# Stacking the parts of q and k by SBUF-to-SBUF transfers in a two-layer attention kernel

### Which function is being tuned?

```python
qkv = x @ qkv_w.T                      # x: (4, 1024, 256) after a layer norm
q, k, v = jnp.split(qkv, 3, axis=-1)   # 16 heads of 16 features
scores = jnp.einsum('bhqd,bhkd->bhqk', q, kh) / jnp.sqrt(jnp.float32(D))
scores = jnp.where(allowed_pos[None, None], scores, NEG)
scores = jnp.where(causal[None, None], -jnp.inf, scores)
p = jax.nn.softmax(scores, axis=-1)
out = jnp.einsum('bhqk,bhkd->bhqd', p, vh)
```

### Which lines change?

The blocks of parts go from `parts` to QS and KS directly, with six transfers a block, one for each slot, instead of one to DRAM and four back. The max rows go from `mrow` to QS with one transfer instead of two. HI now waits for the stacking of the block two before, and `stacked` counts by parity of the block instead of by half. In the plan, STACK takes 2.5 us after LO, and SPILL is gone.

```diff
@@ tile_ops
-            op("act", "HI", hf, i, 0.5, (eng, "QKV", hf, i), ("sp", "SPILL", *two_before))
+            op("act", "HI", hf, i, 0.5, (eng, "QKV", hf, i), ("sp", "STACK", *two_before))
...
-            op("sp", "SPILL", hf, i, 2.5, ("dve", "LO", hf, i))
-            op("sp", "STACK", hf, i, 2.2, ("sp", "SPILL", hf, i))
+            op("sp", "STACK", hf, i, 2.5, ("dve", "LO", hf, i))
@@ sync engine
-                    def max_rows(g, spilled_n, rows):
-
-                        sp.dma_start(scr["mrow"][g], mrow[:]).then_inc(m_spilled, 16)
-                        sp.wait_ge(m_spilled, 16 * spilled_n)
-                        sp.dma_start(QS[MAX_ROW:MAX_ROW + 2, g * G:(g + 1) * G, :],
-                                     scr["mrow"][g].rearrange("(s h i) q -> s h (i q)", s=2, h=G)).then_inc(rows, 16)
+                    def max_rows(g, rows):
+
+                        sp.dma_start(QS[MAX_ROW:MAX_ROW + 2, g * G:(g + 1) * G, :], mrow[:]).then_inc(rows, 16)
...
-                        elif name == "SPILL":
+                        elif name == "STACK":
+
+                            x, f = i // 2, i % 2
+                            dst, slots = ((QS, Q_SLOTS), (KS, K_SLOTS))[x]
                             sp.wait_ge(parts_ready, lo_made["LO", t, i] + 1)
-                            sp.dma_start(scr["parts"][n].rearrange("s p t -> p s t"), parts[:, n % 2, :, :]).then_inc(spilled[n % 2], 16)
-                        elif name == "STACK":
-
-                            x, f = i // 2, i % 2
-                            dst, runs = ((QS, Q_RUNS), (KS, K_RUNS))[x]
-                            sp.wait_ge(spilled[n % 2], 16 * (n // 2 + 1))
-                            for slot, part, run in runs:
-                                sp.dma_start(dst[slot * DH:(slot + run) * DH, f * 8:(f + 1) * 8, t * HALF:(t + 1) * HALF],
-                                             scr["parts"][n, part:part + run].rearrange("s (r h) t -> (s r) h t", r=DH)).then_inc(stacked[t], 16)
+                            for slot, part in enumerate(slots):
+                                sp.dma_start(dst[slot * DH:(slot + 1) * DH, f * 8:(f + 1) * 8, t * HALF:(t + 1) * HALF],
+                                             parts[:, n % 2, part, :]).then_inc(stacked[n % 2], 16)
@@ tensor engine, MAX
-                            for done in stacked[0:1 if MAX_TILES[i][2] < 4 else 2]:
-                                pe.wait_ge(done, 16 * 2 * (len(Q_RUNS) + len(K_RUNS)))
+                            for done in stacked:
+                                pe.wait_ge(done, 16 * (2 if MAX_TILES[i][2] < 4 else 4) * len(Q_SLOTS))
@@ scalar engine, HI
-                                act.wait_ge(spilled[n % 2], 16 * (n // 2))
+                                act.wait_ge(stacked[n % 2], 16 * len(Q_SLOTS) * (n // 2))
```

More of the change, by code:

```diff
@@ L58 @@
 K_SLOTS = (0, 1, 1, 2, 0, 0)
-Q_RUNS = ((0, 0, 2), (2, 0, 1), (3, 0, 1), (4, 1, 2))
-K_RUNS = ((0, 0, 2), (2, 1, 2), (4, 0, 1), (5, 0, 1))
 ONE_PAIR = float(np.array([0x3F803F80], np.uint32).view(np.float32)[0])
@@ L635, in layers @@
         mx_ready, mx_free, ms_ready, mt_ready, mrow_ready = (sem(n) for n in ("mx_ready", "mx_free", "ms_ready", "mt_ready", "mrow_ready"))
-        m_spilled, m_rows = sem("m_spilled"), sem("m_rows")
+        m_rows = sem("m_rows")
         sT_ready, exp_done, pv_done, o_evac, ot_ready, on_done = (sem(n) for n in ("sT_ready", "exp_done", "pv_done", "o_evac", "ot_ready", "on_done"))
@@ L646, in layers @@
         hi_ready, rest_ready, mid_ready, parts_ready = (sem(n) for n in ("hi_ready", "rest_ready", "mid_ready", "parts_ready"))
-        spilled, stacked = [sem("spilled0"), sem("spilled1")], [sem("stacked0"), sem("stacked1")]
+        stacked = [sem("stacked0"), sem("stacked1")]
         vec = sem("vec")
@@ L797, in region @@
             hi_made, rest_made, mid_made, lo_made = nth("act", "HI"), nth("dve", "RE"), nth("act", "MI"), nth("dve", "LO")
-            stored_n, spilled_n = nth("sp", "STORE"), nth("sp", "SPILL")
+            stored_n = nth("sp", "STORE")
             LT = {"LT1": "LN1", "LT2": "SAO", "LT3": "CO0"}
@@ L872, in _ @@
                         sp.dma_start(VW1[:].rearrange("p c n -> p (c n)"), scr["VW1"][b, :, :]).then_inc(ld_vw1, 16)
-                    def max_rows(g, spilled_n, rows):
-                        sp.dma_start(scr["mrow"][g], mrow[:]).then_inc(m_spilled, 16)
-                        sp.wait_ge(m_spilled, 16 * spilled_n)
-                        sp.dma_start(QS[MAX_ROW:MAX_ROW + 2, g * G:(g + 1) * G, :],
-                                     scr["mrow"][g].rearrange("(s h i) q -> s h (i q)", s=2, h=G)).then_inc(rows, 16)
+                    def max_rows(g, rows):
+                        sp.dma_start(QS[MAX_ROW:MAX_ROW + 2, g * G:(g + 1) * G, :], mrow[:]).then_inc(rows, 16)
                     for g in groups[1:]:
                         sp.wait_ge(mrow_ready, g)
-                        max_rows(g, g, m_rows)
+                        max_rows(g, m_rows)
                     if self_phase:
@@ L898, in _ @@
                             sp.dma_start(xin[:, t % 2, :], a["x"][nb, t * P:(t + 1) * P, :]).then_inc(xin_ld[t % 2], 16)
-                        elif name == "SPILL":
-                            sp.wait_ge(parts_ready, lo_made["LO", t, i] + 1)
-                            sp.dma_start(scr["parts"][n].rearrange("s p t -> p s t"), parts[:, n % 2, :, :]).then_inc(spilled[n % 2], 16)
                         elif name == "STACK":
                             x, f = i // 2, i % 2
-                            dst, runs = ((QS, Q_RUNS), (KS, K_RUNS))[x]
-                            sp.wait_ge(spilled[n % 2], 16 * (n // 2 + 1))
-                            for slot, part, run in runs:
-                                sp.dma_start(dst[slot * DH:(slot + run) * DH, f * 8:(f + 1) * 8, t * HALF:(t + 1) * HALF],
-                                             scr["parts"][n, part:part + run].rearrange("s (r h) t -> (s r) h t", r=DH)).then_inc(stacked[t], 16)
+                            dst, slots = ((QS, Q_SLOTS), (KS, K_SLOTS))[x]
+                            sp.wait_ge(parts_ready, lo_made["LO", t, i] + 1)
+                            for slot, part in enumerate(slots):
+                                sp.dma_start(dst[slot * DH:(slot + 1) * DH, f * 8:(f + 1) * 8, t * HALF:(t + 1) * HALF],
+                                             parts[:, n % 2, part, :]).then_inc(stacked[n % 2], 16)
                         elif name == "STORE":
@@ L917, in _ @@
                                 sp.wait_ge(keep_in, 16 * 3)
-                            max_rows(0, n, m_rows)
+                            max_rows(0, m_rows)
                             sp.wait_ge(m_rows, 16 * n)
@@ L923, in _ @@
                         for done in stacked:
-                            sp.wait_ge(done, 16 * 2 * (len(Q_RUNS) + len(K_RUNS)))
+                            sp.wait_ge(done, 16 * 4 * len(Q_SLOTS))
                 @block.gpsimd
@@ L1175, in _ @@
                             if g:
-                                act.wait_ge(m_spilled, 16 * g)
+                                act.wait_ge(m_rows, 16 * g)
                             act.activation(mrow[:], tr_ps[0:2 * G * TT, :].bitcast(BF16)[:, 0:P], ACT.Copy).then_inc(mrow_ready, 1)
@@ L1259, in _ @@
                             if self_phase:
-                                act.wait_ge(m_spilled, 16 * (NG - 1))
+                                act.wait_ge(m_rows, 16 * (NG - 1))
                             o, free = tp_have(act, s, t, i)
@@ L1421, in program @@
         "VW1": nc.dram_tensor("scr_VW1", (B, P, NCH * D), F32, kind="Internal").ap(),
-        "mrow": nc.dram_tensor("scr_mrow", (NG, 2 * G * TT, P), BF16, kind="Internal").ap(),
         "zero": nc.dram_tensor("scr_zero", (2, H * S), BF16, kind="Internal").ap(),
-        "parts": nc.dram_tensor("scr_parts", (8, PARTS, P, HALF), BF16, kind="Internal").ap(),
     }
```

### What did one profiled run look like?

One profiled execution on the slowest core, in us unless ns is written; L12 is line 12 of the kernel. 1 busy time (PEld: TensorE's weight loads), 2 busy tenths in 40 slices (PEclk: granted clock), 3 DMA queues, 4 the chain that ended last, 5 costly groups with the idle time before them and its releaser, 6 DMA issues. The chain is left out here.

```text
span 1916.0 us, 28878 instructions
## 1 busy us (share of the span) xinstructions
PE 1668.4 (87%) x9738; PEld 1118.3 (58%) x9738; DVE 1034.5 (54%) x2072; ACT 957.3 (50%) x2807; POOL 253.7 (13%) x441
## 2 busy tenths in 40 slices
PE   7766599789999799779998799789998899889986
PEld 5553144367887534358886433368886533478875
DVE  4554577175555477176555386176555575345543
ACT  3524056565543256566543256566543266555542
POOL 2011010031111110121111200131110200111111
PEclk9877599899999799899999799899999899889997
DMA  6346420040410110050400200050400300000000
GB/s 214 165 171 136 76 97 2 12 105 8 86 23 6 61 57 2 14 111 1 101 8 9 101 15 3 13 111 1 102 7 9 113 2 3 2 1 1 7 9 9
DMA packets 64439, 94.45 MB, mean 49 GB/s; under 512 B 8215, under 2 KB 58444, under 8 KB 61436
## 3 DMA queue, kind: packets, MB, share of 16 engines
q1 hardware_dynamic: 64294, 92.55, 18.1%
HBM read 59.64 MB, written 32.83 MB: 48 GB/s over the span
## 5 line engine op out<-in xcount | busy, mean ns | idle before, releaser
L1294 DVE TENSOR_REDUCE mxp<-bank 128x1 f32<-128x512 f32 (+3 forms) x608 | 379.1, 659 | 175.2 <-PE bank L975 136.0
L1170 ACT ACTIVATE U<-bank 128x512 f32<-128x512 f32 (+3 forms) x768 | 323.3, 495 | 203.9 <-PE bank L1003 150.7
L1238 ACT ACTIVATE prob<-bank,neg 128x77 f32<-128x77 f32 x1024 | 248.4, 342 | 132.4 <-DVE neg L1381 130.1
L973 PE MATMUL bank<-KS,QS 128*128 128x512 bf16 (+3 forms) x768 | 234.6, 350 | 64.2 <-DMA KS<-scr_parts 35.6
L1000 PE MATMUL bank<-QS,KS 128*128 128x512 bf16 (+3 forms) x768 | 211.3, 334 | 43.3 <-issue 16.9
L1247 ACT COPY probT<-bank 128x512 f32<-128x512 f32 (+1 forms) x192 | 97.9, 521 | 221.3 <-PE bank L1105 220.3
L973 PEld LDWEIGHTS bank<-KS,QS 128*128 128x128 bf16 x768 | 76.6, 102 | 223.3 <-DVE mxp L1294 130.2
L1343 DVE TENSOR_TENSOR cur<-bank,cur 128x256 f32<-128x256 f32 x128 | 54.2, 423 | 269.1 <-PE bank L1055 268.8
L942 POOL TENSOR_SCALAR norms<-norms 128x1 f32<-128x1 f32 x120 | 29.0, 242 | 1262.2 <-DVE norms L1339 1261.6
L1381 DVE TENSOR_REDUCE neg<-bank 128x4 f32<-128x308 f32 x256 | 120.9, 474 | 91.0 <-PE bank L1055 87.9
L1014 PE MATMUL bank<-U,V 128*17 128x512 f32 (+3 forms) x1536 | 160.4, 491 | 0.0
(11 more groups left out here) (169 smaller groups left out, 2475.5 us busy)
## 6 DMA issues: line engine op xcount, KB each, us to landing
scr_parts<-U SPq DMA_DIRECT2D x32, 384.0 KB, 2.8
QS<-scr_parts SPq DMA_DIRECT2D x32, 256.0 KB, 5.2
KS<-scr_parts SPq DMA_DIRECT2D x32, 256.0 KB, 4.9
cur<-in_x SPq DMA_DIRECT2D x5, 1024.0 KB, 5.9
scr_VW<-c_VW SPq DMA_DIRECT2D x4, 1280.0 KB
VW<-scr_VW SPq DMA_DIRECT2D x4, 1280.0 KB, 13.1
scr_A<-c_A SPq DMA_DIRECT2D x4, 1232.0 KB
A<-scr_A SPq DMA_DIRECT2D x4, 1232.0 KB
```

The source lines that it names most:

```text
L973: last = pe.matmul(o[:, c:c + w], QS[:, h, i * P:(i + 1) * P], KS[:, h, k0:k0 + w], start=True, stop=not diag)
L1170: act.activation(probs[:, k % 2, hd, n0:HALF], sT_ps[n % 3][:, n0:HALF], ACT.Exp).then_inc(exp_done, 1)
L1238: last = act.activation(prob[k][:, h * M:(h + 1) * M], sc_ps[i][:, r * M:(r + 1) * M], ACT.Exp, bias=neg16[:, k, h:h + 1])
L1294: return dve.reduce_max(mxp[:, part, hd:hd + per, i], o[:, 0:per * w].rearrange("p (h n) -> p h n", h=per), AX.X)
```

### How fast was the old version?

| | us |
|---|---|
| median of 3 runs | 1914.28 (1908.76 to 1925.21) |
| span of the profiled execution | 1916.0 |
| PE busy | 1668.4 (87%) |
| DVE busy | 1034.5 (54%) |
| ACT busy | 957.3 (50%) |
| POOL busy | 253.7 (13%) |

### Did it help?

The edit cost 0.94% of the run time.

The changed kernel takes 1935.77 us in the median of 6 runs (1932.2 to 1937.28), the kernel before 1914.53 us beside it (1908.76 to 1925.21). The ratio is 1.0094, with a 95% interval of 1.0071 to 1.0117: slower by about 18 us by that ratio, with the two medians 21 us apart.

The account below looks back on a forecast made before the run. The prediction took the preamble's stacking path as bare, with nothing else filling the chip. Preamble minus 4, max rows minus 7, batches minus 6 and plus 6 made minus 11, near 1903 us; 8 in 10 between 1880 and 1932.

Parts of the forecast that it names:

- Six issues and a landing of 7.5 us would make 11 us; minus 4 us in the preamble.: Preamble: last block's way to TensorE's read, 17.3 us, becomes 11 us; after later starts of the parts, minus 4 us.
- What goes: one hop through DRAM per block.: Stacking into QS and KS: DRAM hop goes; six issues, some 3.6 us, replace a spill and four issues, 2.9 us.
- Later starts of the parts give some back.: Preamble: parts starting later take back some of the gain from 17.3 to 11 us, leaving minus 4 us.
- The new order: All engines' orders, planned anew with a shorter stacking step, can shift several microseconds either way; not in the sum.
- Max rows, minus 1.8 us four times.: Max rows: without the spill holding the queue, the last store goes out 1.8 us earlier, four times, minus 7 us.
- Batches, minus 6 and plus 6.: Batches: KS lands about 2 us earlier three times, minus 6; parts held longer, six halves at about 1 us, plus 6.
- The rival, 1935 us by ScalarE standing in order.: ScalarE waits in order for slower stacking, about 4 us per six halves, plus new orders: about 1935 us; no own chance.

### Why was the prediction wrong?

What made the kernel slower is the preamble, from 109.6 to 125.9 us: the direct transfers fill 16 partitions at a time from SBUF, the transfer engines manage no more than about 121 GB/s of them when saturated, and the two part buffers now stay taken until they have landed. Direct transfers of the same rows onto 128 partitions of idle tiles (which leaves the first batch's parts out of QS and KS) took 98.9 us of preamble and 1908.4 us in all; onto 16 partitions, with the same buffers and the same planned order, the one before the change, it was 120.3 and 1930.4 us.

- **"Six issues and a landing of 7.5 us would make 11 us; minus 4 us in the preamble."** This step failed: the preamble took 16.3 us more, not 4 us less. The way from the last part of the last block to TensorE's first read did become shorter, 14.0 us (214.37 to 228.34) instead of 17.3. But the last block itself was ready 20.3 us later in the preamble, since each pair had to wait for the pair before. The prediction put the landing down as a wait after the last issue. The traces show transfer engines that are full while a pair lands: with four buffers and the order of before they stood at their highest busy share, 1.16, for 40 us, and the last landing came 16 us after the last issue. The kernel before was already close to that, with its transfer engines 0.98 busy over 49 us of its preamble, and the sum had no term for what a block costs those engines.
- **"What goes: one hop through DRAM per block."** The hop went, and the transfers' work did not: 768 KB a block at 121 GB/s are 6.5 us, 1152 KB at 193 GB/s were 6.1. The Trainium skill, page "SBUF — State Buffer", section "Door 1: The DMA port swizzle", has transfers go by the number of 16 ports that the partitions reach; by its figure of 27.2 GB/s a port, the four ports of 16 partitions would give an estimated 109 GB/s. The trace agrees in kind (121 GB/s onto 16 partitions). The kernel before, with its stacking cut to one slot of 16 partitions a transfer, moved 162 GB/s from DRAM, half as much again as the estimate, and the measurement decides.
- **"Later starts of the parts give some back."** Named, and far too small: of 17.3 us less 11 us the sum kept 4, which allows 2.3 us, and the parts of the last block came 20.3 us later. With four buffers in the preamble and its order as before the change, the direct transfers' preamble fell from 125.9 to 115.1 us, so hold and order together cost 10.8 us, about half each (4.1 us for the buffers alone, 5.6 us for the order alone). With the wait for the landing alone put into the kernel before, and its transfer queue ordered to allow it, the preamble grew from 109.6 to 125.9 us.
- **The new order "can shift several microseconds either way".** It did, in the preamble: TensorE's MAX tiles of the first half, planned for a stacking of 2.5 us, were set ahead of the second half's last products, and so these waited for a landing that came 9.5 us after the end of the parts (183.48 to 192.95). With the order of before alone the preamble was 5.6 us shorter.
- **Max rows, minus 1.8 us four times.** Right in mechanism, a little large: 1.2 us in the preamble and about 1.5 us at three ends of a batch, minus 5.8 us in all.
- **Batches, minus 6 and plus 6.** TensorE's waits for KS there are gone, and ScalarE's waits for a buffer are about 19 us in three batches, where the sum had put 6. Over these batches four profiles of kernels with the changed code (all but those with the long stop at the loop's head) took 1284.5 to 1285.0 us, and two with the old code 1280.0 and 1274.5, with the max rows' gain already in it. So the batches lost some 5 to 10 us instead of coming out even; no run takes this apart.
- **The rival, 1935 us by ScalarE standing in order.** That the time was met is luck in part. The rival put the loss in six halves of the batches at 4 us each; ScalarE's waits there came near it, 19 us in six halves, but the batches took only 4.6 us more in the two profiles. The other 22 of ScalarE's 41 us of such waits lie in the preamble, which lost 16.3 us and which the rival did not name.

### What carries over to other kernels?

Before a copy through DRAM is shortened, look at the busy share of the transfer engines in that stretch: at 0.98, as here, the price of a change is in engine time, not in hops. The rate can depend on where a transfer lands: about 121 GB/s at full engines onto 16 partitions, 158 GB/s at half-idle ones onto 128. A buffer that was free after a fast first hop is held to the end of the slow second one when the hops are joined, so count the buffers anew, and give the plan of the order the landing that the trace shows.

### What did the runs show of the hardware?

- In one kernel a transfer of 128 KB in 128 rows of 1 KB, from SBUF to SBUF, took 2.1 us from issue to landing onto the 128 partitions that the rows came from, and 6.2 and 4.9 us onto 16 partitions of QS and KS (medians, with the time behind other transfers in it). Against the same kernel with narrow transfers throughout, the engines' busy time was 5.1 us less for each block of six wide ones.
- Bytes said little about the engines' time: with 12.8 MB less the transfers took 19.0% of 1935.1 us instead of 18.1% of 1916.0 us.
- Onto slots of 16 partitions, one slot a transfer, full transfer engines moved 121 GB/s from SBUF and 162 GB/s from DRAM, the second in one stretch of 10 us.
- Two kernels whose loop has the same steps differed by 4 to 5 us at the head of each repeated pass (45.9 and 40.7 us up to the first max rows of the second), the one with more waits ahead of the loop having TensorE stand 4.22 us there with nothing waited for. The Trainium skill, page "Runtime: NRT & Kernel Launch", section "Instruction fetch mechanics", says that a taken branch to code outside the fetched pages stops the engine until it has been brought; the place at the head of the second pass agrees, but no run here shows the fetch itself.
